# An attention LSTM on column groups: scores, gates, state and alpha laid out anew

**Profile.** The page is one execution under the profiler, slowest core; times in us unless marked ns, Lnnn a source line. Parts: engine busy times, 40 slices in busy tenths (PEclk is TensorE's granted clock), DMA queues, the critical chain, the costliest instruction groups (busy, mean ns, idle before and its releaser), DMA issues.

```text
span 2361.7 us, 72856 instructions
## 1 busy us (share of the span) xinstructions
PE 1894.2 (80%) x26557; PEld 1545.2 (65%) x26557; DVE 1336.3 (57%) x4343; ACT 868.6 (37%) x1888; POOL 542.7 (23%) x994
## 2 busy tenths in 40 slices
PE   4499937784499999999999999999918888408990
PEld 1399814552488888888888888888614444207990
DVE  3466664446666666666666666666575555532343
ACT  0211111523433333434333334343425444307880
POOL 0055515040011111111111111111102232065135
PEclk9655569997799999999999999999968999758995
DMA  4000013024000000000000000000000000314113
GB/s 155 17 22 24 22 54 88 28 59 160 1 0 0 0 0 0 0 0 0 0 0 0 0 0 0 0 0 0 1 0 1 0 0 0 89 36 125 57 46 93
DMA packets 72455, 63.62 MB, mean 27 GB/s; under 512 B 13419, under 2 KB 62960, under 8 KB 72162
## 3 DMA queue, kind: packets, MB, share of 16 engines
q1 hardware_dynamic: 66274, 50.58, 6.9%
q0 software_dynamic: 6144, 12.60, 1.9%
HBM read 37.59 MB, written 25.56 MB: 27 GB/s over the span
## 4 chain that ended last, share of the span: by engine, by line
PE 68%; DVE 12%; ACT 7%; issue 6%; POOL 3%; DMA 1%; DVEq 1%; SPq 1%; ACTq 1%; POOLq 0%
PE bank L1269 21%; PE bank L1292 6%; PE bank L672 4%; PE bank L1304 4%; PE bank L1999 3%; PE bank L1239 3%; PE bank L1987 3%; PE bank L698 2%; ACT al L1403 2%; PE bank L1281 2%; PE bank L1246 2%; DVE nmx L1500 2%; PE bank L1689 1%; ACT prb L1779 1%; POOL scratch_slots L2197 1%
## 5 line engine op out<-in xcount | busy, mean ns | idle before, releaser
L1269 PE MATMUL bank<-ctxT,vrow 128*32 128x128 f32 x4096 | 520.1, 275 | 0.1
L1269 PEld LDWEIGHTS bank<-ctxT,vrow 128*32 128x32 f32 x4096 | 417.0, 110 | 16.0 <-ACT ctxT L1399 0.5
L1399 ACT ACTIVATE ctxT<-ctxT 128x256 f32<-128x256 f32 (+3 forms) x512 | 308.7, 626 | 312.4 <-DVE ctxT L1493 312.4
L1493 DVE TENSOR_TENSOR ctxT<-fT,bank 128x256 f32<-128x256 f32 (+3 forms) x512 | 331.6, 668 | 0.8 <-PE bank L1252 0.8
L1612 POOL TENSOR_TENSOR hT<-state,unit 128x32 f32 x128 | 32.3, 252 | 863.6 <-DVE state L1552 863.6
L1292 PE MATMUL bank<-alpha,ctx 128*128 128x6 bf16 (+2 forms) x6144 | 171.4, 164 | 0.0
L1292 PEld LDWEIGHTS bank<-alpha,ctx 128*128 128x128 bf16 x6144 | 162.7, 95 | 0.0
L1538 DVE SCALAR_TENSOR_TENSOR ca<-tz,Call 128x32 f32<-128x32 f32 x128 | 24.6, 192 | 180.7 <-ACT tz L1408 180.7
L1916 POOL TENSOR_TENSOR kblk<-kT,headmask 128x512 f32<-128x512 f32 x64 | 69.6, 1109 | 240.7 <-PE bank L1664 133.7
L672 PEld LDWEIGHTS bank<-hT,kblk 128*128 128x128 f32 x512 | 113.9, 331 | 3.8 <-issue 1.3
L672 PE MATMUL bank<-hT,kblk 128*128 x512 | 115.1, 419 | 0.9 <-ACT enT L725 0.9
(11 more groups left out here) (336 smaller groups left out, 3548.8 us busy)
## 6 DMA issues: line engine op xcount, KB each, us to landing
scratch_slots<-land SPq DMA_DIRECT2D x2, 2560.0 KB, 15.1
scratch_outs<-sortT SPq DMA_DIRECT2D x4, 1280.0 KB, 6.0
wexp<-in_wexp SPq DMA_DIRECT2D x1, 4112.0 KB
vraw<-in_ctx SPq DMA_DIRECT2D x64, 64.0 KB, 2.3
wexp<-in_wexp SPq DMA_DIRECT2D x1, 3072.0 KB, 11.1
scratch_slots<-sortd SPq DMA_DIRECT2D x1, 3072.0 KB, 12.6
sortd<-scratch_slots SPq DMA_DIRECT2D x4, 768.0 KB, 8.2
scratch_outs<-sortd SPq DMA_DIRECT2D x4, 768.0 KB, 4.1
```

The source lines that it names most:

```text
L1269: last = nc.tensor.matmul(bank[2 + h][0:HB, 0:P], vrow[:, B - 2 - 2 * p:B - 2 - 2 * p + HB], ex[:, b:b + 2, :].rearrange("p b t -> p (b t) ...
L1399: nc.scalar.activation(e, e, ACT.Tanh).then_inc(s_ex, 1)
L1493: nc.vector.tensor_tensor(ex[:, bs, :], fT[:, bs, :], bank[h][:, 2 * n0:2 * (n0 + count)].unsqueeze(2).to_broadcast([P, 2 * count, S]), AL ...
```

**Old kernel.**

| | before |
|---|---|
| median time of three runs | 2362.79 us |
| time of the profiled execution, its span | 2363.49 us, 2361.7 us |
| TensorE busy (matmul) | 1894.2 us (80%) |
| VectorE busy | 1336.3 us (57%) |
| ScalarE busy | 868.6 us (37%) |
| GpSimd busy | 542.7 us (23%) |
| mean granted TensorE clock | 0.877 |
| the recurrence's loop | from about 621 to 1686 us of the span |

**Task.**

```python
f_proj = jnp.einsum('bnf,fa->bna', feats, Wf) + b_att
def step(carry, embed_t):
    h0, c0 = carry
    e = jnp.tanh(f_proj + (h0 @ Wh)[:, None, :])
    scores = jnp.einsum('bna,a->bn', e, v)
    alpha = jax.nn.softmax(scores, axis=-1)
    attn = jnp.einsum('bn,bnf->bf', alpha, feats)
    x = jnp.concatenate([embed_t, attn], axis=1)
    h0n, c0n = _lstm_cell(x, h0, c0, W_ih0, W_hh0, b_ih0, b_hh0)
    h1, c1 = _lstm_cell(h0n, h0n, c0n, W_ih1, W_hh1, b_ih1, b_hh1)
    return ((h0n, c0n), h1)
```

**Change tried.**

- Scores: pair p of sequences writes to column group p mod 4 (32 partitions each) in place of always the first. The maximum and the exponential then run on 128 partitions.
- Gates: the state or the attended vector (fp32, 32 columns) is the weight and `wx` moves; gate g goes to column group g. The result has sequences on partitions, and a TensorE transpose turns it back after the tanh. The bf16 splits of weights, state and attended vector are gone.
- The embedding's share of the gates, with the bias, is computed for all positions ahead of the loop (`pre`), staged by GpSimd and added by one product with the identity.
- Alpha is split through views of the upper 16 bits of fp32 values: three VectorE operations in place of four, and the first chunk of sums comes after them.
- Warming matmuls (results unused): one of 512 columns before the first scores, two before the gates' transpose; before there were three of 256 columns at one place.
- `SUMS` has 2, 4, 5, 5 pairs in place of 2, 4, 3, 7. The load of the second layer's expert weights moves from ahead of the loop to behind the recurrence.

```diff
-        SUMS = ((0, 2), (2, 4), (6, 3), (9, 7))
+        SUMS = ((0, 2), (2, 4), (6, 5), (11, 5))
...
+            for n in range(NW):
                 for g in range(4):
-                    for a, b in PRODUCTS:
-                        nc.tensor.matmul(bank[4 + h][:, g * HB:(g + 1) * HB],
-                                         wx3[:, which, a, g * D:(g + 1) * D], parts(b), start=False,
-                                         stop=False, skip_group_check=True)
+                    if n >= 1:
+                        pe.wait_ge(s_fT if g < 2 else s_preD, START + (NW if g < 2 else 0) + 2 * (n - 1) + g % 2 + 1)
+                    nc.tensor.matmul(bank[2 + g][:, :], wx[:, EMB, g * D:(g + 1) * D], hT[:, n * W:(n + 1) * W],
+                                     start=True, stop=True).then_inc(s_fps, 1)
...
             def keep_warm(count):
                 for _ in range(count):
-                    nc.tensor.matmul(bank[7][:, 0:4 * B], b1p[:, :], gsel[:, :, :].rearrange("p g b -> p (g b)"),
+                    nc.tensor.matmul(bank[7][:, :], ones[:, :], ctx3[:, 0, 0:4, :].rearrange("p n f -> p (n f)"),
                                      start=True, stop=True, skip_group_check=True)
...
-            def gates_known(k, h, t):
+            def gates_known(k, h):
                 pe.wait_ge(s_tz, reached(k - 1))
-                nc.tensor.matmul(bank[4 + h][:, 0:4 * HB], b1p[:, :], gsel[:, :, 0:HB], start=True,
-                                 stop=False, skip_group_check=True)
-                gates(h, EMB, lambda b: e3[:, b, bass.ds(t * B + h * HB, HB)])
-                nc.tensor.matmul(bank[2 + h][0:HB, 0:P], own[:, 0:HB], own[:, B:B + P], start=True, stop=False)
+                pe.wait_ge(s_known, START + k + 1)
+                nc.tensor.matmul(bank[4 + h][:, 0:D], known[:, h, :], ident[:, :], start=True, stop=False,
+                                 skip_group_check=True)
+                nc.tensor.matmul(bank[2 + h][:, 0:P], own[:, 0:P], own[:, P:2 * P], start=True, stop=False,
+                                 skip_group_check=True)
...
                         b = h * HB + 2 * p
-                        last = nc.tensor.matmul(bank[2 + h][0:HB, 0:P], vrow[:, B - 2 - 2 * p:B - 2 - 2 * p + HB],
+                        g, q = p % 4, p // 4
+                        last = nc.tensor.matmul(bank[2 + h][HB * g:HB * g + HB, 0:P],
+                                                vrow[:, VCOL - 2 * q:VCOL - 2 * q + HB],
                                                 ex[:, b:b + 2, :].rearrange("p b t -> p (b t)"),
-                                                start=False, stop=p == HB // 2 - 1)
+                                                start=False, stop=q == HB // 8 - 1, skip_group_check=True)
...
-            def gates_state(k, h):
-                pe.wait_ge(s_st, START + 5 * k + 5)
-                gates(h, STA, lambda b: st3[:, h, b, :])
+            def gates(h, operand, k, stop):
+                for g in range(4):
+                    last = nc.tensor.matmul(bank[4 + h][HB * g:HB * g + HB, 0:D], operand,
+                                            wx[:, k, g * D:(g + 1) * D], start=False, stop=stop,
+                                            skip_group_check=True)
+                return last
...
-                for b, step in ((0, 2), (1, 5), (2, 6)):
-                    pe.wait_ge(s_atc, START + 6 * k + step)
-                    for g in range(4):
-                        for a in range(3 - b):
-                            last = nc.tensor.matmul(bank[4 + h][:, g * HB:(g + 1) * HB],
-                                                    wx3[:, ATT, a, g * D:(g + 1) * D], at3[:, h, b, :], start=False,
-                                                    stop=b == 2, skip_group_check=True)
-                last.then_inc(s_z, 1)
+                pe.wait_ge(s_atc, START + 2 * k + 2)
+                gates(h, at[:, h, 1, :], ATT, True).then_inc(s_z, 1)
+            def gates_turned(k, h):
+                pe.wait_ge(s_tz, START + k + 1)
+                nc.tensor.transpose(bank[h][:, 2 * P:3 * P], tz[:, h, :], ident[:, :]).then_inc(s_zT, 1)
             def step(k, h, then):
-                gates_state(k, h)
                 turned(k, h)
                 if then is not None:
                     project(k + 1, 1 - h)
-                    keep_warm(3)
-                    gates_known(k + 1, 1 - h, then)
+                    gates_known(k + 1, 1 - h)
+                    gates(1 - h, state[:, 1 - h, :], STA, False)
+                    keep_warm(1)
                     scores(k + 1, 1 - h, (0,))
                 attention(k, h)
                 if then is not None:
                     scores(k + 1, 1 - h, (1, 2))
                 gates_attention(k, h)
+                keep_warm(2)
+                gates_turned(k, h)
                 if then is not None:
                     scores(k + 1, 1 - h, (3,))
...
-                alT = bank[h][:, 0:HB]
-                alc.mark(nc.vector.tensor_copy(alpha3[:, h, 0, :], alT))
-                if more:
-                    sums(k + 1, 1 - h, (0,))
-                alc.wait()
-                alc.step(nc.vector.tensor_tensor(alrest[:, h, :], alT, alpha3[:, h, 0, :], ALU.subtract))
-                alc.step(nc.vector.tensor_copy(alpha3[:, h, 1, :], alrest[:, h, :]))
-                alc.mark(nc.vector.tensor_tensor(alpha3[:, h, 2, :], alrest[:, h, :], alpha3[:, h, 1, :],
+                alc.step(nc.vector.tensor_copy(by_pair(alpha[:, h, 0, :]), alT))
+                alc.step(nc.vector.tensor_tensor(alpha[:, h, 1, :], alpha[:, h, 0, :], upper[:, h, 0, :],
+                                                 ALU.subtract))
+                alc.mark(nc.vector.tensor_tensor(alpha[:, h, 2, :], alpha[:, h, 1, :], upper[:, h, 1, :],
                                                  ALU.subtract))
                 alc.ended()
                 if more:
-                    sums(k + 1, 1 - h, (1, 2))
+                    sums(k + 1, 1 - h, (0, 1, 2))
...
-                atc.mark(nc.vector.tensor_tensor(a3[:, 0, :], a[:, 0, :], rs[:, h, :], ALU.mult))
-                atc.step(nc.vector.tensor_tensor(a[:, 1, :], a[:, 0, :], rs[:, h, :], ALU.mult))
-                atc.step(nc.vector.tensor_tensor(a[:, 2, :], a[:, 1, :], a3[:, 0, :], ALU.subtract))
-                atc.step(nc.vector.tensor_copy(a3[:, 1, :], a[:, 2, :]))
-                atc.mark(nc.vector.tensor_tensor(a3[:, 2, :], a[:, 2, :], a3[:, 1, :], ALU.subtract))
+                atc.mark(nc.vector.tensor_tensor(a[:, 1, :], a[:, 0, :], rs[:, h, :], ALU.mult))
                 atc.ended()
-                dve.wait_ge(s_tz, START + k + 1)
-                z = tz[:, h]
+                dve.wait_ge(s_zT, START + k + 1)
+                z = bank[h][:, 2 * P:3 * P].rearrange("p (g b) -> p g b", g=4)
+                cell.mark(nc.vector.tensor_copy(zg[:, h, :], z[:, 3, :]))
...
+            sp.wait_ge(s_x3, START + NW)
+            sp.dma_start(wexp1[:, :, 0:FCW + F1], A["wexp1"]).then_inc(s_wexp, 16)
```

More of the change, by code:

```diff
@@ L228, in build @@
         prs = sbf0("prs", [P, 2, W])
-        s_w0 = sem("s_w0")
+        s_wexp = sem("s_wexp")
         s_lgT = sem("s_lgT")
@@ L303, in build @@
         W2 = sbr1("W2", [P, 2, 4 * D])
-        b1c = sbr1("b1c", [4, 2, D])
-        b1r = sbr1("b1r", [4, D])
-        b1p = sbr1("b1p", [P, D], BF16)
+        b1c = sbr1("b1c", [P, 2, 4])
         b2c = sbr1("b2c", [P, 2, 4])
-        gsel = sbr1("gsel", [P, 4, B], BF16)
-        own = sbr1("own", [2, B + P], BF16)
+        own = sbr1("own", [2, 2 * P], BF16)
         ones = sbr1("ones", [P, P], BF16)
@@ L317, in build @@
         state = sbr1("state", [P, 2, HB])
[L318 to L321, removed]
+        unit = sbr1("unit", [P, P])
+        known = sbr1("known", [P, 2, P])
+        nmx = sbr1("nmx", [P, 2])
         al = sbr1("al", [P, 2, P])
-        alpha3 = sbr1("alpha3", [P, 2, 3, HB], BF16)
-        alrest = sbr1("alrest", [P, 2, HB])
+        alpha = sbr1("alpha", [P, 2, 3, HB])
+        upper = alpha[:, :, :, :].rearrange("p h k b -> p (h k b)").bitcast(BF16)\
+            .rearrange("p (h k b w) -> p h k b w", h=2, k=3, w=2)[:, :, :, :, 1]
         rs = sbr1("rs", [P, 2, HB])
-        at = sbr1("at", [P, 2, 3, HB])
-        at3 = sbr1("at3", [P, 2, 3, HB], BF16)
-        tz = sbr1("tz", [P, 2, 4, HB])
+        at = sbr1("at", [P, 2, 2, HB])
+        tz = sbr1("tz", [P, 2, P])
+        zg = sbr1("zg", [P, 2, HB])
         ca = sbr1("ca", [P, 2, 2, HB])
         tc = sbr1("tc", [P, 2, HB])
-        t2 = [e3[:, n, :].bitcast(F32).rearrange("p (g w) -> p g w", g=4) for n in (0, 2)]
-        c2 = e3[:, 1, :].bitcast(F32).rearrange("p (g w) -> p g w", g=4)
+        spent = pre[:, :, :, :, :].rearrange("p t h g b -> p (t h g b)")
+        t2 = [spent[:, n * 4 * W:(n + 1) * 4 * W].rearrange("p (g w) -> p g w", g=4) for n in (0, 2)]
+        c2 = spent[:, 4 * W:8 * W].rearrange("p (g w) -> p g w", g=4)
         s_w1 = sem("s_w1")
```

(162 more changed lines are left out.)

18 lines of the change are left out of this document (9 added, 9 removed).

**Effect.** Change in run time: +3.3%.

The kernel with the change takes 2440.66 us (median of four runs, 2439.03 to 2444.96), the kernel before 2363.32 us in the same rounds: the ratio is 1.0329, with a 95% interval of 1.0313 to 1.0345. It is 3.3% slower, where 4.4% faster was forecast.

What follows compares the result with a forecast made beforehand. A chain through all engines, no longer TensorE, sets the half-step: 7.35 us, 0.93 us less, saving 119 us over the loop; 9 us is lost ahead of it. Sum 2253 us, plus a few for missed waits: 2260 us, range 2200 to 2325.

Steps and rivals of the forecast that it cites:

- three wider warming matmuls: In the loop: the change's three wider warming matmuls should prevent TensorE's clock from falling; no cost was given for them.
- a smaller danger: With TensorE less busy its clock may fall, as ahead of the loop, where 0.64 was granted; no chance given.
- TensorE's work at some 5 us: In each half-step: overlapping column groups cut TensorE's work to some 5 us, so a chain through all engines sets it.
- The strongest way to be slower: In the loop: four column groups take turns, half-step about 9.6 us, time 2540 us; chance of slower overall 0.13.
- the scores of a half-step at about 1 us: In each half-step: 32 score passes, 3.8 us before, cost about 1 us if four column groups overlap.
- the 0.25 us forecast: In each half-step: each fp32 gate product, 8 passes, 0.94 us one by one, costs about 0.25 us with overlap.
- The sum of the chain: Half-step of 7.35 us: maximum to alpha 1.09, on to the reduction 3.65, product through the longer cell 2.6 us.
- a cost of 9 us: Ahead of the loop: 64 new embedding passes of 0.47 us, 30 us, against about 21 us of splits that go.

**Why the prediction was wrong.**

**The main cause: TensorE was left with waits, its clock fell to 0.62 of full speed on average in the loop, and the slower passes took more than the shorter chain had saved.** At full clock the changed half-step takes 7.21 us, against 8.28 us before; for the 127 half-steps of the loop that is 127 x 1.07 = 136 us to gain. At the clock that was granted it takes 8.87 us on average: 127 x 1.66 = 211 us lost. The balance, 75 us, is the measured loss. With five more warming matmuls behind the last scores and one more before the first, the clock was 0.99, the half-step 7.21 us and the time 2227.11 us, 5.8% under the kernel before, with the rest of the change untouched.

**The step that failed** was the sentence that three wider warming matmuls should prevent a falling clock: with them in place the clock of the loop was 0.62. That the clock may fall was named, as a smaller danger, without a price and without a chance of its own; the range ended at 2325 us. The forecast's own chain could have shown it. It put TensorE's work at some 5 us of a half-step of 7.35 us, so over 2 us of waits, where the view of waits shows none for the kernel before; and three warming matmuls, at two places, leave most of that open (five of them added 1.19 us to the chain at full clock, so three are some 0.7 us). Measured at full clock were 7.21 - 5.59 = 1.62 us without a matmul on record, 0.16 us of it for lack of a record. The longest wait, up to 1.24 us before the transpose of alpha, had no warming matmul in it. With three there, of the same size, the clock rose from 0.62 to 0.96 and the time fell to 2239.07 us.

The Trainium skill says in "TensorE: Matmul & The Clock Gate", Part 1, that the throttled clock is the default, that activity releases it, and that there are two levels. On the two levels the trace agrees: in the half-microsecond windows the clock is 0.50 or 1.00, and between them only where it changes.

**The three warming matmuls** were counted as a protection at no cost. With all three left out, the kernel took 2400.6 us in one run: less than with three, although the clock was lower still (0.52). In a half-step at the low clock the chain of waits runs through TensorE from the transpose of alpha to that of the gates, and the warming matmuls stand in it with 0.54 and 0.63 us, and with 0.33 us more where a record is missing.

**The strongest way to be slower** that the forecast named, the four column groups taking turns, did not happen. In the kernel with five more warming matmuls 18 passes of scores took 0.77 us; with all scores in one group 17 took 1.98 us at the same clock. But the gain was sized too high. The forecast had the scores of a half-step at about 1 us; the chunks took 0.41 + 0.77 + 0.55 = 1.73 us at full clock, against 3.8 us before. The first chunk, 0.41 us for four passes, is only two pairs of sequences and so uses only two of the four groups. The gate products came to 0.30 us for the eight passes of the attended vector, and 0.36 us for those of the state, near the 0.25 us forecast.

The Trainium skill gives 2.38 times for three column groups and 512 columns (the same page, Part 3, "Measured speedup vs the span model"); no run here has that shape. For four groups and 128 columns in fp32 the two figures above give 1.98/17 against 0.77/18 us for a pass, 2.7 times.

**The sum of the chain was right at full clock.** Forecast were 7.35 us for a half-step; the seven that ran wholly at full clock took 7.21 to 7.22 us. Its terms held as well. In one of the seven the way from the maximum (923.42 us) to alpha (924.55) took 1.13 us, forecast 1.09; from there to the reduction (927.93) 3.38 us, forecast 3.65; from there to the next maximum (930.44) 2.51 us, forecast 2.6. That is 7.02 us; the exponential, which ScalarE runs behind the cell's tanh, came 7.21 us after the one before. So the mechanism (from TensorE's work to a chain through all engines) holds at full clock. Its form hides the trap: a chain through all engines means that TensorE waits in it.

**Ahead of the loop** a cost of 9 us was forecast, and the loop's first exponential came 1.8 us later. Two gains that the forecast did not count are in the 1.8 us: the products that open this stage began 3.1 us earlier (572.96 against 576.06 us; why is not shown), and the work of the first step up to its exponential took 5.60 in place of 7.26 us, 1.66 us less. The new products against the splits so cost 1.8 + 3.1 + 1.66 = 6.6 us; the 64 passes took 27.72 us, not 30.

**What to carry to other kernels.**

When a change takes work off TensorE and the chain moves to other engines, list TensorE's waits in the new chain and price the half-clock case from its own rows, as an outcome with a chance of its own. Place warming work where TensorE waits, and measure whether it suffices: here three warming matmuls in the longest wait brought 202 us, and the three that stood elsewhere cost 40 us compared with none (one run). Read the granted clock of a stage before reading its durations, and look for repetitions at both levels: seven half-steps at full clock told the time of the repaired kernel (2440.66 - 211 = 2230 us, against 2227.11 us measured).

**What the runs showed of the hardware that was not expected.**

- No wait of TensorE in the loop was longer than 1.24 us, and the clock fell all the same, again and again. In the kernel before, and in the one with five more warming matmuls behind the last scores, TensorE had almost no waits and the clock was 1.00 and 0.99.
- A wait alone does not tell it. With all scores in one column group TensorE waited for the exponential in each of the 127 half-steps, 99.5 us in all and up to 0.8 us at a time, and the clock was 1.00 in 117 of them. In the later attention stage of the kernel after, TensorE waits about 0.9 us before each set of eight transposes, every 6.7 us, and the granted clock from 1900 to 2000 us was 1.00:

```profile
1912.02 1.09 PE L1694 MATMUL bank<-ident,prb 128*128 128x128 f32 x8 [0.92 <-ACT prb L1784]
1900.00:2000.00 100.00, 85.50 (x842) 49.52 (x856) 55.05 (x135) 42.24 (x91) 30.64 (x30) 1.00 0.00 0
```

- VectorE and ScalarE did not slow down with TensorE: in half-steps with a granted clock of 1.00 and of 0.56 their busy time was the same within 0.03 us (4.82 and 4.85, 3.38 and 3.40 us).
- Column groups gained less in the short first chunk: from 0.62 us in one group to 0.41 us for four passes, but from 1.22 to 0.55 us for ten. The four passes are two pairs and use two groups, the ten use all four; how much of the difference that makes was not tested apart.
- Matmul records can be missing where it matters: of the 381 warming matmuls of the loop only 191 are on record, and the gaps look like waits. The weight loads are all there, so compare the two counts.
